# Reading four table rows early, one layer ahead of a transpose, and ten more fills in a routed feed-forward stage

**Trace summary.** One profiled execution on the slowest core, in us unless ns is written; L12 is line 12 of the kernel. 1 busy time (PEld: TensorE's weight loads), 2 busy tenths in 40 slices (PEclk: granted clock), 3 DMA queues, 4 the chain that ended last, 5 costly groups with the idle time before them and its releaser, 6 DMA issues. The chain is left out here.

```text
span 212.5 us, 5385 instructions
## 1 busy us (share of the span) xinstructions
PE 180.9 (85%) x1764; PEld 134.9 (63%) x1764; DVE 136.2 (64%) x505; ACT 137.2 (65%) x238; POOL 98.4 (46%) x162
## 2 busy tenths in 40 slices
PE   0185897989999999998999988899958999999980
PEld 0054433535454545445689877789957999999970
DVE  3569969394756658967128888858401667767651
ACT  2124869898999999998753774431502777777740
POOL 6751417451524324634336266788600355445551
PEclk9999999999999999999999999999996999999995
DMA  4600094969496788995000001224924343333100
GB/s 105 195 0 2 0 170 99 195 140 220 90 209 117 183 115 184 152 261 190 0 5 0 0 3 50 75 95 154 210 51 122 88 112 106 88 104 96 34 12 0
DMA packets 45309, 21.42 MB, mean 101 GB/s; under 512 B 32077, under 2 KB 43344, under 8 KB 45281
## 3 DMA queue, kind: packets, MB, share of 16 engines
q1 hardware_dynamic: 42480, 17.23, 37.4%
q0 software_dynamic: 1504, 3.17, 4.8%
q10 hardware_dynamic: 1296, 0.67, 1.4%
HBM read 9.36 MB, written 4.81 MB: 67 GB/s over the span
## 5 line engine op out<-in xcount | busy, mean ns | idle before, releaser
L603 ACT ACTIVATE arena<-psum 128x1024 f32<-128x1024 f32 x64 | 63.2, 1033 | 5.8 <-PE psum L1236 5.1
L580 POOL DMA_INDIRECT out<-arena x23 | 22.5, 978 | 33.8 <-DVE arena L1190 33.8
L1249 PE MATMUL psum<-arena,vaug 128*32 128x256 f32 x512 | 35.1, 393 | 0.3 <-ACT oT L619 0.3
L1236 PE MATMUL psum<-arena 64*128 64x256 bf16 x256 | 25.9, 286 | 1.4 <-ACT arena L603 1.2
L1179 DVE TENSOR_TENSOR hpre<-psum,b1j 128x512 f32<-128x512 f32 x23 | 15.9, 691 | 16.4 <-PE psum L1541 16.3
L1541 PE MATMUL psum<-tTj,w1j 128*128 128x128 f32 x184 | 25.7, 286 | 0.0
L1550 PE MATMUL psum<-w2s,hj 128*128 x184 | 24.5, 276 | 0.6 <-ACT hj L764 0.6
L1541 PEld LDWEIGHTS psum<-tTj,w1j 128*128 128x128 f32 x184 | 23.9, 203 | 0.0
L764 ACT ACTIVATE hj<-hpre 128x512 f32<-128x512 f32 x23 | 14.5, 631 | 13.2 <-DVE hpre L1179 13.2
L1550 PEld LDWEIGHTS psum<-w2s,hj 128*128 128x128 f32 x184 | 22.4, 192 | 1.0 <-issue 1.0
L1249 PEld LDWEIGHTS psum<-arena,vaug 128*32 128x32 f32 x512 | 13.6, 111 | 12.9 <-issue 7.0
(11 more groups left out here) (207 smaller groups left out, 355.0 us busy)
## 6 DMA issues: line engine op xcount, KB each, us to landing
arena<-slots SPq DMA_DIRECT2D x23, 129.0 KB, 2.1
w1s<-in_w SPq DMA_DIRECT2D x8, 256.0 KB, 3.5
w2s<-in_w SPq DMA_DIRECT2D x8, 256.0 KB, 3.3
xin<-in_x SPq DMA_DIRECT2D x1, 768.0 KB, 7.8
slots<-padrec SPq DMA_DIRECT2D x5, 129.0 KB, 4.4
slots<-padrec ACTq DMA_DIRECT2D x4, 129.0 KB, 4.3
b2b<-in_b SPq DMA_DIRECT2D x1, 512.0 KB, 6.0
out<-arena POOLq DMA_INDIRECT x23
```

Of the source, the lines that this page charges most:

```text
L580: pool.indirect_dma_start(out_rows, bass.IndirectOffsetOnAxis(ap=recj[:, j, IDENT:].bitcast(I32), axis=0), oj[:, j, :], None, bounds_check ...
L603: act.activation(expo[j % 4][:, :, :, :].rearrange("p t e n -> p t (e n)"), lg_view(j % 2), ACT.Exp).then_inc(s("exp_ready"), 1)
L1236: i = pe.matmul(logit_banks[j % 2][e][:, t * N:t * N + N], keysT[p][rows, t, j, :], qrysT[p][rows, :, j, :], start=True, stop=True)
L1249: i = pe.matmul(pv_bank[32 * jj:32 * jj + 32, half * N:half * N + N], vaug[p][:, t, 4 * g + jj, :], expo[(2 * g + jj // 2) % 4][:, jj % 2, ...
```

**Old kernel.**

- median of 3 runs: 213.2 us (212.94 to 214.93)
- profiled execution, its own time: 214.28 us
- its span: 212.5 us
- TensorE matmul busy: 180.9 us (85%)
- VectorE, ScalarE, GpSimd busy: 136.2, 137.2, 98.4 us
- mean granted TensorE clock: 0.982
- transposes of `tokensT`, line 1534: 23, one a tile
- first layer, line 1541: 184 matmul records, 25.7 us
- second layer, line 1550: 184 matmul records, 24.5 us
- fills, line 1371: 158 records, 19.4 us

**Computes.**

```python
x = x + attn(layernorm(x), ...)              # x: 8 x 256 x 128, f32
x = x + ffn(layernorm(x), switch_w, switch_b, w1, b1, w2, b2)

def ffn(x, ...):                             # E = 8 experts, F = 512
    t = x.reshape(-1, d)                     # 2048 tokens of 128
    p = softmax(t @ switch_w + switch_b)
    routes, pmax = argmax(p), max(p)
    out = zeros_like(t)
    for e in range(8):
        y = gelu(t @ w1[e] + b1[e]) @ w2[e] + b2[e]
        out = where(routes == e, y, out)
    return out * pmax[:, None]
```

**Modification.** SP reads the rows of the first four tiles once the table is ready, ahead of its waits for the scatters and the pads; later tiles read theirs as before. On TensorE the first tile's first layer stands ahead of the second tile's transpose. After the last scatter was issued, 28 fills stand where 18 stood.

```diff
+            def row_of(j):
+                return sp.value_load(col_at(rtab, j), min_val=0, max_val=NSLOT - P)
+
             def load_rec(j, k, turn):
-                row = sp.value_load(col_at(rtab, j), min_val=0, max_val=NSLOT - P)
-
+                row = first_rows[j] if j < RING else row_of(j)
                 ge(sp, s("tj_ready"), j - RING + 1)
                 sp.dma_start(at_j(recj, j), slots[bass.ds(row, P), :]).then_inc(s(f"rec_loaded{k}"), 16)
 
             sp.wait_ge(s("table_ready"), 1)
+            first_rows = [row_of(j) for j in range(RING)]
             sp.wait_ge(s("sorted"), TILES * 16)
             sp.wait_ge(s("padded"), (E + 1) * 16)
             tiles_of_experts(load_rec)
...
             pe.wait_ge(s("scattered"), 8)
-            keep_busy(18)
+            keep_busy(28)
...
             tokensT(0, 0, 0)
+            layer1(0, 0, 0)
             tokensT(1, 1, 0)
-            layer1(0, 0, 0)
```

**After the run.** About level: a run takes 0.45% less time than it did.

The kernel after takes 212.09 us, the median of 22 runs (211.77 to 213.0); the kernel before takes 213.03 us over its 22 runs (211.63 to 214.93). The ratio is 0.9955, with a 95% interval from 0.9937 to 0.9973: a gain of 0.45%, or 0.94 us, inside the predicted range and 0.6 us short of the point. The runs after lie close together, those before are spread over 3.3 us.

The account below looks back on a forecast made before the run. The bound was one chain: last scatter, SP's row read and load, landing, then TensorE almost gapless. The first layer ending 1.6 us earlier plus some 0.1 us gave 1.7 us, so 211.5 us, range 210.5 to 212.8.

Parts of the forecast that it names:

- The end follows the first tile, the steady tiles do not change: From last scatter to tail: one chain sets the end, so the first tile's gain is the end's; 23 tiles run almost gapless.
- Loads leave about 0.6 us earlier, and closer together: SP's first two loads: issued about 156.6 and 157.2, not 157.20 and 158.33; tiles land about 0.6 and 1.1 us earlier.
- The first transpose stays where it was, behind the longer fills: TensorE before the first tile: ten more fills take about 2.3 us, end near 159.3; the transpose starts at 159.36 anyway.
- The 0.7 us of an earlier first layer: First tile's first layer on TensorE: starts after ScalarE's copy near 160.1, not at 160.81.
- The half clock goes: TensorE at 160.50 to 162.70: no gap above about half a microsecond, so full clock instead of 0.50.
- The sum of 1.7 us: First layer ending near 161.1 instead of 162.73, 1.6 us, plus some 0.1 us up to the first second layer.
- first layer 1.06 us instead of 1.92: First tile's first layer on TensorE: at full clock it takes 1.06 us, as at 165.42, not 1.92.
- The range of 210.5 to 212.8 us: Whole kernel: predicted range around 211.5 us; chances 0.33 faster by over 1%, 0.60 within 1%, 0.07 slower by over 1%.
- The clock falls during the fills, and the time becomes 214.7 us: Rival at the longer fills: 20 records take some 4.6 us, the transpose waits 2 us, about 214.7 us; no separate chance.
- The clock only falls later, and 212.5 us are left: Rival on TensorE: the clock falls later, as before, leaving 0.7 us of gain, 212.5 us; no separate chance.

**Why the range held and the gain was about half of the forecast.**

The forecast was a gain of 1.7 us, to 211.5 us, by three means: SP issues the first loads earlier, more fills keep TensorE's clock up, and the first layer no longer waits for the second tile. Measured were 0.94 us, to 212.09 us.

**The main cause of the measured time is the ten more fills: their end sets the start.** With these alone, rows read late and the old order kept, the kernel took 212.09 us against 213.1 us before: the whole of the change. They keep TensorE busy until about 7.5 us after the last scatter, when the first tile is there. In both traces, of the change and of the fills alone, TensorE neither idles ahead of the first tile nor loses its clock over the first layers (1.00 in both), and the first of these begins at the same distance from the last scatter, 8.22 and 8.21 us. The narrow spread fits a start that the fills set: 21 of the 22 runs after lie between 211.77 and 212.29 us, while the runs before go from 211.63 to 214.93.

The mean granted clock of each execution points the same way. Of 70 executions of the kernel before, 25 had 0.976 or less, and each of these took 212.65 us or more; of the 34 with 28 fills, 22 of the change and 12 of the fills alone, none had so little. The eight traces of these kernels agree: in the five where TensorE had no gap over half a microsecond ahead of the first two first layers, the clock stayed at 1.00 there, and in two of the three with a gap of 1 us or more it fell to 0.50.

**The early rows and the new order added nothing to the median, since 28 fills hide them.** In the trace after, the first tile landed between 157.7 and 158.2 us, and its transpose ran at 158.75, right behind the last fill. The first layer began 0.73 us after the transpose with the change, and 0.73 us after it with the fills alone. That second trace is of an execution whose scatters landed early, its first load leaving 4.59 us after the last scatter against 5.52 us in the trace before; what the fills alone do at a late landing was not traced.

The fills are not the only way to a gain. With 18 fills, early rows and the new order the kernel took 211.52 us, so early loads do pay where the fills let them, though the runs were spread over 3.1 us. With 24 fills and the rest of the change it took 211.32 us: the last four fills cost about 0.77 us. A trace with early rows, 24 fills and the old order agrees: from the last scatter to the third tile's first layer it takes 11.28 us, against 12.05 after the change. What the early rows or the new order add to 24 fills is not known, as 24 fills alone were not run.

Point by point:

- *The end follows the first tile, the steady tiles do not change.* Right: from the third tile's first layer to the end of the span both traces take 47.1 us.
- *Loads leave about 0.6 us earlier, and closer together.* Right: with early rows the load left 0.16 us after the scatters had landed, against 0.78 before, and the second 0.55 us after it, against 1.13. SP's wait had room for the reads: after the change they begin at 151.1, and the first load leaves at 155.76.
- *The first transpose stays where it was, behind the longer fills.* Right, 7.49 us after the last scatter against 7.68, but the consequence was not drawn: if the fills set the start, early loads can gain nothing ahead of it. The 0.7 us of an earlier first layer were put down to the early rows and the new order; in the trace of the fills alone, with its early landing, the first layer began at the same place.
- *The half clock goes.* Right as far as it was traced: the clock over the first layers was 1.00 after the change and with the fills alone.
- *The sum of 1.7 us.* This is the step that failed, by its base. From the last scatter to the third tile's first layer the trace before took 13.74 us and the trace after 12.05: 1.69 us, the forecast sum almost to the digit. Of these, 0.91 us are an earlier first layer (forecast 0.7), and 0.78 us the shorter way from there on at full clock (forecast 0.86 for the first layer and 0.1 behind it). But that trace before was of an execution of 214.28 us, 1.25 above the median of 213.03. In a second trace of the unchanged kernel, of 212.4 us, the clock over the same first layers was 1.00, and the same way took 12.61 us: against that execution the change gains 0.56 us, all of it by the earlier first layer. The measured 0.94 lies between. The term "first layer 1.06 us instead of 1.92" was taken as paid in every execution, and it is not. The Trainium skill, "TensorE: Matmul & The Clock Gate", Part 1: The HAM clock gate, says of the start of a kernel that the number of matmuls at the low clock differs between runs. Here, far from the start, the 0.50 and the 1.00 at the same place of the same kernel are a difference of that kind.
- *The range of 210.5 to 212.8 us.* It held because it was wide enough for half of the sum, which is in part luck: the sum took the gain of one long execution off the median of all.
- *The clock falls during the fills, and the time becomes 214.7 us.* It did not happen in the trace after the change (1.00 from 151.13 to 158.70), and no run after it took more than 213.0 us. The 214.7 also does not follow from its terms as written: a wait of 2 us on 213.2 would give 215.2, and the half microsecond less was not accounted for. One execution of the change with 24 fills took 214.02 us; there the clock had fallen ahead of the last scatters (0.79 over 134 to 142 us), and the last scatter itself started 1.9 us later than in the trace after.
- *The clock only falls later, and 212.5 us are left.* Not seen with 28 fills. With 18 fills, early rows and the new order it did so in the traced execution: the clock was 1.00 over the first tile's first layer and 0.50 over the second tile's, and that execution took 212.43 us.

How often the clock falls at the first layers of the kernel before stays open: two executions were traced, one with and one without. The mean clock of an execution gives a hint. Of the 47 executions of the kernel before that were measured together with the fills alone, seven had a mean clock of 0.995 or more and took 211.7 to 212.12 us, with a median of 211.76. Five such executions of the fills alone have a median of 212.05 us, and six of the change, measured at another time, of 212.09 us. So where the clock falls nowhere, the change seems to be no gain and perhaps 0.3 us of loss; its gain is what it saves in the others. None of these seven was traced, and why they were that short is not shown. A lower mean clock does not say where it fell, nor that it cost time: one execution before with 0.983 took 211.4 us.

**What to carry to other kernels.**

Work of no use that keeps an engine's clock up is itself a start time: size it to end when the data lands, by the landings of several executions and not by the idle gap of one trace, and look whether the first real instruction after it still waits for data. If it does not, a faster load behind it is worth nothing. Before a wait or a low clock of a single trace goes into a sum, compare that execution's own time with the median of the runs: here it stood 1.25 us above, and the forecast gain came out 0.76 us too large.

**What was not expected of the hardware.**

The time from the start of the last scatter to the step at which SP saw all of them landed varied between executions of nearly the same code, and was 4.74, 4.72, 4.00, 4.01 and 5.02 us in the five traces whose chain shows it, though the scatters move the same records. And the fall of the clock is no plain function of the one idle gap ahead of it: after 1.54 and 0.61 us without work, in the second trace of the kernel before, TensorE stayed at 1.00; after 1.01, 0.46 and 0.35 us, with the early rows, the new order and 18 fills, it stood at 0.50 in the second tile's first layer.
